# A new order of four VectorE steps in the first stage of a linear-attention and mixture-of-experts kernel

## The diff under test

In VectorE's `stage1` the order of four parts is new. The query features `qf` come ahead of the lists' sum. The product of exponentials and mask, `gm`, stands between the statistics and their aggregation, rather than ahead of `pre`. The wide one-hot `oha` stands at the end of the pass, behind the digits `rka` and `rkb`, rather than between aggregation and the sum of the gates. Waits move with their instructions; no other engine's program changes.

```diff
                     stt(kf[:, :, :], ek[:, :, :], 1.0, kv_ps[:, :, 0:D], ALU.min, ALU.add).then_inc(kf_rdy, 1)
+                if a:
+                    dve.wait_ge(eq_rdy, a.at(1, 1))
+                    need(dve, o_mm, a.at(1))
+                    stt(qf[:, :], eq[:, :], 1.0, q_ps[:, :], ALU.min, ALU.add).then_inc(qf_rdy, 1)
                 if p:
                     dve.wait_ge(list_mm, p.at(1, 1))
                     need(dve, list_sum, p.at(1))
                     tt(lsum[:, :], lsum[:, :], list_ps, ALU.add).then_inc(list_sum, 1)
-                if a:
-                    dve.wait_ge(eq_rdy, a.at(1, 1))
-                    need(dve, o_mm, a.at(1))
-                    stt(qf[:, :], eq[:, :], 1.0, q_ps[:, :], ALU.min, ALU.add).then_inc(qf_rdy, 1)
...
-                if r:
-                    dve.wait_ge(route0, r.at(14, 11))
-                    dve.wait_ge(lexp_rdy, r.at(1, 1))
-                    need(dve, gates_rdy, r.at(1))
-                    tt(gm[:, :, :], lexp[:, :, :], mask[:, :, :], ALU.mult).then_inc(route0, 1)
                 if a:
                     dve.wait_ge(rz_rdy, a.at(2, 2))
                     dve.wait_ge(ldx[a.par], a.half(32, 32))
...
                     dve.wait_ge(pre_rdy, a.at(TT, TT))
-                    stats_of(pre, stats, mv, a, mv_rdy)
-                if l:
-
-                    dve.wait_ge(dg_rdy, l.at(2, 2))
-                    need(dve, list_mm, l.at(1))
-                    ts(oha[:, :, :, :].rearrange("p t e a -> p (t e) a"), dga[:, :, :], 0.0, None, ALU.is_equal).then_inc(oha_rdy, 1)
+                    for k in range(TT):
+                        dve.bn_stats(stats[:, k, :], pre[:, k, :]).then_inc(mv_rdy, 1)
+                if r:
+                    dve.wait_ge(route0, r.at(14, 11))
+                    dve.wait_ge(lexp_rdy, r.at(1, 1))
+                    need(dve, gates_rdy, r.at(1))
+                    tt(gm[:, :, :], lexp[:, :, :], mask[:, :, :], ALU.mult).then_inc(route0, 1)
+                if a:
+                    dve.wait_ge(mv_rdy, a.at(8, 4))
+                    settle(dve)
+                    for k in range(TT):
+                        dve.bn_aggr(mv[:, k, :], stats[:, k, :]).then_inc(mv_rdy, 1)
...
                     dve.wait_ge(rank0, r.at(4, 3))
                     tt(rkb[:, :], rnk[:, :], rka[:, :], ALU.subtract).then_inc(rank0, 1)
+                if l:
+
+                    dve.wait_ge(dg_rdy, l.at(2, 2))
+                    need(dve, list_mm, l.at(1))
+                    ts(oha[:, :, :, :].rearrange("p t e a -> p (t e) a"), dga[:, :, :], 0.0, None, ALU.is_equal).then_inc(oha_rdy, 1)
```

## What the kernel has to compute

```
qkv = x @ W;  q, k, v = split(qkv)
q = elu(q) + 1;  k = elu(k) + 1
KV = k^T v;  Z = 1 / (q . sum(k) + eps)
x = layernorm(x + (q KV) * Z)
logits = x @ gate_w.T;  probs = softmax(logits)
topk_w, topk_idx = top_k(probs, 4);  topk_w /= sum(topk_w)
slot = position of (token, expert) in the list of its expert, at most 128
routed = sum over chosen experts of gate * down(silu(g) * u)
x = layernorm(x + routed + shared(x))
```

## The kernel as it stood

| | |
|---|---|
| time, median of 3 (lowest, highest) | 1816.99 us (1816.09, 1823.87) |
| the profiled execution, time and span | 1824.31 us, 1822.3 us |
| VectorE / GpSimd / TensorE / ScalarE busy over the span | 76% / 76% / 79% / 54% |
| VectorE busy, 120 to 160 us and 160 to 200 us | 35.40 and 35.42 of 40 us |
| granted TensorE clock, 120 to 200 us | 1.00 |
| `oha` on VectorE, starts of two passes | 162.55 and 175.41 us |
| `oha` on VectorE, first and last start of 16 | 57.6 and 250.8 us |
| `dgb` on GpSimd, start and length | 166.51 us, 1.96 us |
| waits of VectorE, one pass: `lsum`, the maxima of the logits, `mv` | 0.37, 0.30, 0.16 us |

### Its profile

The page is one execution under the profiler, slowest core; times in us unless marked ns, Lnnn a source line. Parts: engine busy times, 40 slices in busy tenths (PEclk is TensorE's granted clock), DMA queues, the critical chain, the costliest instruction groups (busy, mean ns, idle before and its releaser), DMA issues.

```text
span 1822.3 us, 23730 instructions
## 1 busy us (share of the span) xinstructions
PE 1438.3 (79%) x6020; PEld 861.6 (47%) x6020; DVE 1384.7 (76%) x2716; ACT 975.8 (54%) x1676; POOL 1389.5 (76%) x980
## 2 busy tenths in 40 slices
PE   4777744426899889988899889988985888999980
PEld 3666543312344334433344334433433666997770
DVE  3888831113999999999999999999996477568884
ACT  1555511104665666556665666566642466887760
POOL 2555565754999999999999999999992677647776
PEclk7999955557999999998998999989998899999995
DMA  5433277423312332223322331234212223545552
GB/s 143 121 91 119 82 239 156 62 39 129 129 59 87 123 134 85 73 109 134 111 80 76 134 134 59 86 122 153 71 75 80 86 74 90 152 130 153 158 141 81
DMA packets 201421, 198.61 MB, mean 109 GB/s; under 512 B 22664, under 2 KB 180296, under 8 KB 197064
## 3 DMA queue, kind: packets, MB, share of 16 engines
q1 hardware_dynamic: 178568, 172.09, 28.9%
q0 software_dynamic: 22784, 25.71, 7.1%
HBM read 138.31 MB, written 61.90 MB: 110 GB/s over the span
## 4 chain that ended last, share of the span: by engine, by line
PE 38%; DVE 23%; issue 13%; POOL 6%; DMA 2%; ACT 2%; DVEq 2%; POOLq 0%; SPq 0%; ACTq 0%
PE bank L1287 14%; DVE hst L1647 12%; PE bank L1242 6%; DVE prod L1663 2%; PE bank L1403 2%; PE bank L1380 2%; PE bank L1393 2%; POOL yg L855 2%; PE bank L1404 2%; PE bank L1377 2%; PE bank L1276 2%; PE bank L1300 1%; PE bank L1240 1%; PE bank L1254 1%; DVE st L1458 1%
## 5 line engine op out<-in xcount | busy, mean ns | idle before, releaser
L794 POOL TENSOR_TENSOR dbx<-u,ball 128x1024 f32<-128x1024 f32 x256 | 613.4, 2492 | 5.2 <-POOL u L825 2.8
L1647 DVE TENSOR_TENSOR_SCAN hst<-bank,dbx 128x512 f32<-128x512 f32 x512 | 592.0, 1205 | 9.4 <-ACT bank L998 5.2
L1287 PE MATMUL bank<-prod,ident 128*128 128x512 f32 x1024 | 518.2, 644 | 19.0 <-DVE prod L1663 15.1
L998 ACT ACTIVATE bank<-dt,aneg 128x511 f32<-128x511 f32 x512 | 346.3, 687 | 274.9 <-DVE hst L1647 273.2
L1287 PEld LDWEIGHTS bank<-prod,ident 128*128 128x128 f32 x1024 | 209.3, 207 | 262.3 <-issue 213.4
L1663 DVE TENSOR_TENSOR prod<-hst,bank 128x1024 f32<-128x1024 f32 x192 | 233.4, 1216 | 17.2 <-DVE hst L1647 13.8
L803 POOL TENSOR_TENSOR prod<-hst,call 128x1024 f32<-128x1024 f32 x64 | 160.6, 2509 | 27.4 <-DVE hst L1647 27.3
L855 POOL DMA_INDIRECT yg<-expert_rows,row_of x128 | 127.3, 995 | 59.3 <-issue 36.3
L1271 PE MATMUL bank<-parts,sel_c 128*128 128x512 bf16 x192 | 76.7, 401 | 73.7 <-DVE prod L1663 73.0
L1242 PE MATMUL bank<-x2T,inc 128*128 128x512 f32 x256 | 116.1, 596 | 0.0
L843 POOL DMA_INDIRECT sorted_rows<-x3b,row_of x80 | 78.4, 981 | 30.1 <-issue 25.5
(11 more groups left out here) (287 smaller groups left out, 2870.3 us busy)
## 6 DMA issues: line engine op xcount, KB each, us to landing
ball<-b_rows SPq DMA_DIRECT2D x32, 2048.0 KB, 7.0
call<-b_rows SPq DMA_DIRECT2D x16, 1024.0 KB, 9.4
xr<-sorted_rows SPq DMA_DIRECT2D x48, 256.0 KB, 4.0
expert_rows<-yu SPq DMA_DIRECT2D x48, 256.0 KB
xg_rows<-xg SPq DMA_DIRECT2D x16, 320.0 KB, 2.5
xt<-in_x SPq DMA_DIRECT2D x16, 256.0 KB, 3.0
xT<-in_xT SPq DMA_DIRECT2D x16, 256.0 KB, 3.2
resid_rows<-zero SPq DMA_DIRECT2D x16, 256.0 KB, 3.3
```

The source lines that it names most:

```text
L794: gp.tensor_tensor(dbx[n % NDB][:, :, :], u[s.par][:, :, :], ball[:, n:n + 1, :].to_broadcast([P, NH, SEQ]), ALU.mult).then_inc(dbx_rdy, 1)
L998: act.activation(da_ps[h][:, 1:SEQ], dt_[s.par][:, h, 1:SEQ], ACT.Exp, scale=aneg[:, h, n:n + 1]).then_inc(da_rdy, 1)
L1287: last = mm(y_ps[:, h, :], ident[:, :], from_[:, h, :], start=False, stop=(n == NS - 1), skip_group_check=True)
L1647: dve.tensor_tensor_scan(h_of[:, h, :], da_ps[h][:, :], dbx[n % NDB][:, h, :], 0.0, ALU.mult, ALU.add).then_inc(scan_rdy, 1)
```

## Forecast, written ahead of the run

A ring through VectorE, TensorE's products and ScalarE's logits copy was taken to set each first-stage pass; -0.66 - 0.05 + 0.60, about -0.1 us a pass, 1 to 3 us over fifteen passes, gave 1815 us, range 1808 to 1822 us.

## Timing with the edit

Run time stayed within half a per cent, down by 0.41%.

The changed kernel takes 1811.09 us (median of 7 runs, 1808.06 to 1814.86), against 1817.16 us for the kernel before (median of 7, 1816.09 to 1823.87). The ratio is 0.9959, with a 95% interval of 0.9943 to 0.9975: 6.1 us faster.

The account below looks back on a forecast made before the run.

Parts of the forecast that it names:

- the attention sum coming earlier: VectorE, first stage: the product behind the statistics takes about 0.3 us, bringing the attention sum ahead by 0.66 us a pass.
- The step that failed: Between aggregation and normalising on VectorE: removing the wide one-hot brings at most 0.1 us, as normalising needs GpSimd's reciprocal root.
- The cost behind the digits: End of VectorE's pass: the one-hot ends later, so TensorE's list products start 0.6 us later, gate-up and logits behind them.
- Queries ahead of the lists' sum: VectorE: queries fill the wait for the list products, but VectorE then waits for the logits; gives nothing by itself.
- The strongest way to the other side: GpSimd's narrow subtraction delays the wide one-hot; list products start some 1.9 us later, about 1843 us; slower by over 0.5%: 0.05.

## Review

### Why the prediction was right in direction and range, and where a step and two sizes were wrong

**Main cause: the product of exponentials and mask no longer runs beside GpSimd's wide subtraction.** Ahead of the attention sum it took 0.73 to 0.85 us in ten of the 16 passes of the kernel before; behind the statistics it takes 0.27 or 0.28 us in 15 of 16, and the step from the maxima to the attention sum falls from 3.62 to 3.03 us. With this move alone the kernel took 1811.65 us against 1821.00 us on the same chip (0.9947, 0.9927 to 0.9966), and a pass 12.25 us in place of 12.83. With the old order and the subtraction halved, so that it ended before the product began (one run of a kernel that leaves out half of the list entries), the product took 0.29 us and a pass 12.42 us. So of the 0.58 us that the move alone brings about 0.41 is the blocking, and about 0.17 that the product now stands in a gap.

The prediction put 0.66 us a pass on the attention sum coming earlier; the trace shows 0.59, as VectorE now stands idle for 0.13 us between the reciprocal and the sum that reads it (150.47 to 150.60). What the product costs in its new place the prediction left out of its sum. It costs nothing: from the attention sum to the aggregation it is 2.18 us before and 2.19 after, as the product fills the 0.16 us that VectorE waited there and overlaps its neighbours at both ends.

The trace of before alone bears it out. In every slow case the product ends 0.14 to 0.15 us behind the subtraction, whenever it began, and where the subtraction was over it is short:

```profile
76.92 3.67 POOL L664 TENSOR_TENSOR dga<-rka,iota_a 128x2048 bf16<-128x2048 f32 x1 [0.73 <-DVE ohb L1487]
90.33 3.67 POOL L664 TENSOR_TENSOR dga<-rka,iota_a 128x2048 bf16<-128x2048 f32 x1 [1.29 <-DVE ohb L1487]
156.34 3.67 POOL L664 TENSOR_TENSOR dga<-rka,iota_a 128x2048 bf16<-128x2048 f32 x1 [0.73 <-DVE ohb L1487]
```

```profile
79.90 0.84 DVE L1517 TENSOR_TENSOR gm<-lexp,mask 128x128 f32<-128x128 f32 x1
94.48 0.29 DVE L1517 TENSOR_TENSOR gm<-lexp,mask 128x128 f32<-128x128 f32 x1
159.32 0.84 DVE L1517 TENSOR_TENSOR gm<-lexp,mask 128x128 f32<-128x128 f32 x1
```

The subtractions end at 80.59, 94.00 and 160.01; the products end at 80.74, 94.77 and 160.16. The changed kernel has one such case too: in the last pass the product started at 227.69 us, beside a subtraction that ended at 228.03, and took 0.50 us.

The product reads two tensors from SBUF. The Trainium skill, SBUF — State Buffer, section "Who interferes with whom", states that a VectorE instruction with two SBUF inputs contends with a GpSimd instruction that reads SBUF, and that the shared ports go to whoever issues first for its whole instruction, while the other blocks fully. The three pairs and the halved subtraction agree with it on who waits: 0.84, 0.29 and 0.84 us, and 0.29 us. On how long, the traces have a little less than the whole overlap: in all six kernels the later instruction grows by the time that both run, less 0.13 to 0.16 us (at 79.90 us, 0.69 us together and 0.55 us longer). The queries' and the keys' steps read PSUM for one input, and beside the narrow subtraction they took 0.68 or 0.69 us, as without it.

**The step that failed: taking the wide one-hot from ahead of normalising was said to bring at most 0.1 us, and it brings 0.34.** The prediction took the end of GpSimd's reciprocal root as fixed. It was not: the wide one-hot held up GpSimd's small add in front of the root. The add takes 0.46 to 0.48 us in all passes where the one-hot runs beside it (before, with the product alone moved, with the one-hot put back into the whole change, with the subtraction halved) and 0.23 us in the two kernels where it doesn't (the whole change, and the one-hot alone moved). The root ended 0.24 us ahead of normalising's start before (VectorE was still busy with other steps) and 0.13 us after. So of the 0.34 us the shorter add is 0.24, and the smaller distance 0.11. The sign stood in the trace of before: the same add took 0.23 us at 44.87, ahead of the first one-hot of all (57.6 us), and 0.47 us beside that one:

```profile
44.87 0.23 POOL L680 TENSOR_SCALAR rstd<-mv 128x4 f32<-128x4 f32 x1 [21.78 <-DVE mv L1462]
57.86 0.47 POOL L680 TENSOR_SCALAR rstd<-mv 128x4 f32<-128x4 f32 x1 [3.50 <-DVE mv L1462]
```

The same section of the Trainium skill (SBUF — State Buffer, "Who interferes with whom") says that `tensor_scalar` can enter modes that use the ports shared with GpSimd, and that GpSimd then blocks if it comes second. The 0.47 against 0.23 us fit that for the one-hot, a 16-bit `tensor_scalar` from SBUF to SBUF; which mode it ran in no run here shows.

**The cost behind the digits was oversized.** The prediction put 0.60 us a pass on the list products waiting for the one-hot; they start 0.48 us later relative to normalising, and the maxima 0.46 us later. The sum had allowed 0.2 us from the end of the one-hot to the first list product, where the trace shows 0.06 us (157.03 to 157.09) and, in the next pass, 0.09.

**The sum.** Forecast: -0.66 - 0.05 + 0.60, about -0.1 us a pass and 1815 us. Measured: -0.59 - 0.34 + 0.46, about -0.5 us a pass and 1811.09 us. The direction and the range of 1808 to 1822 us held; the gain was two to six times the 1 to 3 us forecast, because the large terms nearly cancel and two errors, 0.29 and 0.14 us a pass, point the same way, with only 0.07 against them. Each of the two is larger than the forecast net of 0.1 us, so that the direction held was in part luck: had they pointed the other way, the kernel would have come out slower.

**Queries ahead of the lists' sum give nothing**, as forecast: with and without them, beside the moved product and with the one-hot in its old place, a pass takes 12.25 us. What they do beside the moved one-hot was not run. The forecast had VectorE wait longer for the logits instead; there it waited 0.40 us in one pass for GpSimd's narrow subtraction, and in the whole change for both (0.32 and 0.51 us in one pass). **The one-hot's move is a small loss.** Moved alone it made a full-clock pass 0.09 us longer and the kernel 1825.79 us against 1821.00 (1.0028, 1.0015 to 1.0042), of which the passes explain 1.4 us; put back into the whole change, a pass falls from 12.36 to 12.25 us. So of the three moves one earns the gain, one is idle, and one gives back about 0.1 us a pass.

**The strongest way to the other side did not come.** It was that GpSimd's narrow subtraction would take the shared path ahead of the one-hot and hold it up by some 1.9 us a pass, for about 1843 us. The one-hot started first (156.34, the subtraction 156.69) and took 0.69 us; the subtraction grew from 1.96 to 2.15 us instead. The same held in all passes, with 0.34 to 0.41 us between the subtraction's start and the one-hot's end.

What stays open: the traces of the kernel before and of the one with the one-hot alone moved have two and four passes at a granted clock of 0.88 to 0.89, 1.2 to 1.7 us longer than the others; the other four traces have a clock of 1.00 from 60 to 208 us. Whether a shorter pass keeps the clock up, or chance does, was not tried.

### What to carry to other kernels

An instruction that takes two or three times what others of its size take may have been waiting inside its own busy time. Look at what the neighbour engine runs then and compare the two ends; the cure is a place in the order where the neighbour is idle, and a free one is behind another wait. When work is moved off a chain, ask in both directions whom it held up: its old neighbours on the other engine get faster, and its readers start later.

### What the runs showed of the hardware

- A blocked instruction shows no idle time: in the kernel before, the product `gm` was "busy" 0.73 to 0.85 us for 0.28 us of work, and its end follows that of GpSimd's subtraction by 0.14 to 0.15 us in all ten cases.
- The blocking goes both ways and depends on who starts first. Beside the wide one-hot, GpSimd's add of 128x4 elements took 0.47 us in place of 0.23, and the narrow subtraction 2.15 to 2.21 us in place of 1.95; the one-hot, which came first, took its usual 0.66 to 0.69 us. Of the time that two instructions ran together, the later one lost all but 0.13 to 0.16 us, wherever one of these three pairs met, in all six kernels.
- In a pass at a lower granted TensorE clock (0.88 over 77.0 to 91.5 us of the kernel before), the list products took 1.68 us in place of 1.10 and the gate-up products 2.40 in place of 1.35. The pass took 14.5 us, and the product that follows it took 0.29 us, as the subtraction was over by then: part of the lost time came back.
